# Causal masks moved off TensorE, score slots of one PSUM bank, and a new order of blocks in a fused attention and FP4 feed-forward kernel

## The edit

The masks of blocks 2 to 7 in the maxima are added by VectorE, in the same instruction as the reduction (one per head, where one for two heads was enough before). In blocks 0 to 5 the scores of the diagonal, all but those of the first pair, aren't masked; GpSimd sets their exponentials to zero instead. The banks of PSUM are dealt out anew: three score slots of one bank, one bank for the weighed sum, and four for maxima, feed-forward and projection, of which the planner takes whichever is free first. An exponential thus has at most 512 columns, and there are 384. The blocks come in another order, and the parameters of the planner's priorities are other ones. Attention rows of two head groups are packed by DMA into one tile of 128 rows, so that the projection needs 3 or 2 products for 4. The queries' layout lets the row of maxima land with one DMA instead of four; input loads, stores and slot loads are split and ordered by the planner.

```diff
-BLOCKS = ([(hg, qb) for hg in range(HGS - 2) for qb in range(QB)]
-          + [(hg, qb) for hg in range(HGS - 2, HGS) for qb in reversed(range(QB))])
+BLOCKS = ((0, 0), (1, 0), (0, 1), (1, 1), (2, 1), (2, 0), (3, 1), (3, 0))
-SCORE_SLOTS, PROB_STEPS = 2, 2
-
-EARLY_JOBS, EARLY_BANKS = ("x", "v"), 2
-LATE_JOBS, LATE_BANKS = ("gates", "xq", "wd", "gu", "h0", "h1", "down", "tile", "row", "even", "proj"), 3
+SCORE_BANKS, PROB_STEPS = 3, 2
+SIDES = HG * SHARE
+KEEP_BLOCKS = (0, 1, 2, 3, 4, 5)
+ADDED_BLOCKS = (2, 3, 4, 5, 6, 7)
+PAIRED = {(0, 0): (1, 0), (0, 1): (1, 1), (2, 1): (3, 1)}
+WO_ROWS = {(0, 1): 0, (2, 3): 1, (2,): 2, (3,): 3}
+BANKS = 8
+ACC_BANK = SCORE_BANKS
+LATE_BANKS = tuple(range(ACC_BANK + 1, BANKS))
+HALVED = 2
+def kept(b, pair):
+    return b in KEEP_BLOCKS and pair >= max(1, QT * BLOCKS[b][1])
+def masked(b, pair):
+    return pair >= QT * BLOCKS[b][1] and not kept(b, pair)
...
             def max_tile(job):
-                if first + keys == (j + 1) * PAIR:
+                if b not in ADDED_BLOCKS and first + keys == (j + 1) * PAIR:
                     for h in range(heads):
                         at = h * keys + j * PAIR - first
-                        mm = nc.tensor.matmul(bank[:, at:at + P], identb[:], futureb[:],
+                        mm = nc.tensor.matmul(bank[:, at:at + P], identb[:], futureb,
...
-            def score(n, b, at, pair, off, h):
+            def score(n, b, at, pair, off, side, h):
-                if n >= SCORE_SLOTS:
-                    pe.wait_ge(probs_ready, n - SCORE_SLOTS + 1)
+                if n >= SCORE_BANKS:
+                    pe.wait_ge(probs_ready, n - SCORE_BANKS + 1)
                 width = GROUP - off
-                bank = score_slot(n)
-                for side in range(SHARE):
-                    k0, q0 = pair * PAIR + side * P, qb * GROUP + off
-                    mm = nc.tensor.matmul(bank[:, side, 0:width], ks[s][0:ALL_ROWS, h, k0:k0 + P],
-                                          qs[s][0:ALL_ROWS, h, q0:q0 + width], start=True, stop=True)
-                    if side == 0 and pair >= QT * qb:
-                        mm = nc.tensor.matmul(bank[:, 0, 0:P], futureb[:], identb[:],
-                                              start=False, stop=True, skip_group_check=True)
+                bank = score_bank(n)
+                k0 = pair * PAIR + side * P
+                mm = nc.tensor.matmul(bank[:, 0:width], ks[s][0:ALL_ROWS, h, k0:k0 + P],
+                                      qs[s][0:ALL_ROWS, qb, h, off:off + width], start=True, stop=True)
+                if side == 0 and masked(b, pair):
+                    mm = nc.tensor.matmul(bank[:, 0:P], futureb, identb[:],
+                                          start=False, stop=True, skip_group_check=True)
                 mm.then_inc(score_full, 1)
 
             def weigh(step, b, at, pair, off):
-                pe.wait_ge(probs_ready, (step + 1) * HG)
+                pe.wait_ge(probs_ready, (step + 1) * SIDES)
+                if kept(b, pair):
+                    pe.wait_ge(probs_kept, keep_no["keep", b, at, pair, off, 0, HG - 1] + 1)
...
             def project(job):
-                for hg in hgs:
-                    mm = nc.tensor.matmul(job_bank(job)[:, 0:DIM], att[:, hg * QB + qb, t % QT * P:(t % QT + 1) * P],
-                                          woT[:, hg, :], start=(hg == hgs[0]), stop=(hg == hgs[-1]))
+                for rows in terms:
+                    mm = nc.tensor.matmul(job_bank(job)[:, 0:DIM], att[:, rows[0] * QB + qb, t % QT * P:(t % QT + 1) * P],
+                                          woT[:, WO_ROWS[rows], :], start=(rows == terms[0]), stop=(rows == terms[-1]))
...
-                nc.scalar.activation(prob[:, n % PROB_SLOTS, :, 0:width], score_slot(n)[:, :, 0:width],
+                nc.scalar.activation(prob[:, (step * HG + h) % PROB_SLOTS, side, 0:width], score_bank(n)[:, 0:width],
                                      ACT.Exp, scale=HEAD ** -0.5).then_inc(probs_ready, 1)
...
+            def keep(n, b, at, pair, off, side, h):
+                pool.wait_ge(probs_ready, n + 1)
+                mine = prob[:, (n // SIDES * HG + h) % PROB_SLOTS, side, 0:P]
+                nc.gpsimd.affine_select(out=mine, in_=mine, pattern=[[1, P]], compare_op=ALU.is_ge, fill=0.0, base=0,
+                                        channel_multiplier=-1).then_inc(probs_kept, 1)
...
             def reduce_tile(job):
+                if b in ADDED_BLOCKS and first + keys == (j + 1) * PAIR:
+                    dve.wait_ge(futures_set, 2)
+                    dve.wait_ge(consts_ready, 3)
+                    for h in range(heads):
+                        mine = job_bank(job)[:, h * keys:(h + 1) * keys]
+                        last = nc.vector.tensor_tensor_reduce(
+                            out=mine, in0=mine, in1=futures[:, GROUP - keys:GROUP], scale=1.0, scalar=MASK, op0=ALU.add,
+                            op1=ALU.max, accum_out=top[:, j % QT, h0 + h, c:c + 1])
+                    last.then_inc(bank_free[bank_of(job)], 1)
+                    return
...
             def place_row(b):
-                for h in range(HG):
-                    sp.dma_start(qs[hg][MASK_ROWS:ALL_ROWS, h, qb * GROUP:(qb + 1) * GROUP],
-                                 row[h * PARTS * QT:(h + 1) * PARTS * QT, b % 2, :]).then_inc(row_landed[b], 16)
+                sp.dma_start(qs[hg][MASK_ROWS:ALL_ROWS, qb, :, :], row[:, b % 2, :]).then_inc(row_landed[b], 16)
...
+            def pack_rows(b):
+                for h in range(HG):
+                    sp.dma_start(att_of(mate)[h * VW + HEAD:(h + 1) * VW, :], att_of(b)[h * VW:h * VW + HEAD, :]
+                                 ).then_inc(packed[b], 16)
```

More of the change, by code:

```diff
@@ L1 @@
+import itertools
 from contextlib import ExitStack
@@ L79, with __init__, add @@
 class Uses:
[L83 to L102, removed]
+    def __init__(self):
+        self.jobs, self.counts = {}, [0] * BANKS
+    def add(self, job, bank):
+        self.jobs[job] = bank, self.counts[bank]
+        self.counts[bank] += 1
     def place(self, job):
@@ L107, in total @@
     def total(self, bank):
-        return len([b for b, _ in self.jobs.values() if b == bank])
+        return self.counts[bank]
 LN_PARTS = ((0,), (1,), tuple(range(2, GROUPS)))
-BLOCKS = ([(hg, qb) for hg in range(HGS - 2) for qb in range(QB)]
-          + [(hg, qb) for hg in range(HGS - 2, HGS) for qb in reversed(range(QB))])
+BLOCKS = ((0, 0), (1, 0), (0, 1), (1, 1), (2, 1), (2, 0), (3, 1), (3, 0))
 LAST = len(BLOCKS) - 1
 LAST_BLOCK_OF = [max(b for b, (_, block) in enumerate(BLOCKS) if block == qb) for qb in range(QB)]
-SCORE_SLOTS, PROB_STEPS = 2, 2
@@ L123 @@
+BANKS_OF = {"x": (3, 4), "v": (3,), **{kind: LATE_BANKS for kind in (
+    "gates", "xq", "wd", "gu", "h0", "h1", "down", "tile", "row", "even", "proj")}}
+EARLY_USED = (3, 4)
 PROB_SLOTS = PROB_STEPS * HG
 POOL_KINDS = ("h", "down", "x", "gate")
[L128 to L133, removed]
@@ L153, in loads_of, with halves_of, att_rows, rows_in @@
 def loads_of(hg):
-    return LOADS + 2 * (EARLY_EXTRAS <= hg < SLOTS)
+    if hg < HALVED:
+        return LOADS
+    return LOADS_OF_STACK * (len(STACK) + (EARLY_EXTRAS <= hg < SLOTS))
+HALVED = 2
 ALL = "all"
+def halves_of(hg):
+    return range(QB) if hg < HALVED else (ALL,)
+def att_rows(qb):
+    first = [(a, b) for a, b in ((0, 1), (2, 3)) if PAIRED.get((a, qb)) == (b, qb)]
+    paired = [hg for pair in first for hg in pair]
+    return first + [(hg,) for hg in range(HGS) if hg not in paired]
+def rows_in(qb, part):
+    last = BLOCKS[LAST_BLOCK_OF[qb]][0]
+    return [rows for rows in att_rows(qb) if (last in rows) == bool(part)]
 QUANT = ([("gate", n) for n in range(len(GATE_PIECES))]
@@ L207, in make_plan, with add @@
     streams, step, releases = {}, {}, {}
-    def add(stream, name, engine, ns, *deps, first=1.0, lag=100.0, frees=None):
-        step[name] = (engine, ns, deps, first, lag)
+    def add(stream, name, engine, ns, *deps, first=1.0, lag=100.0, frees=None, moves=0.0):
+        step[name] = (engine, ns, deps, first, lag, moves)
         streams.setdefault(stream, []).append(name)
@@ L220, in act_ns, with bring @@
         return w * act_col + 95
[L223 to L227, removed]
+    def bring(stream, name, kb, *deps, first=0.05):
+        add(stream, name, "sp", 470.0, *deps, first=first, lag=1000.0, moves=dma_ns(kb))
+    bring("in", ("x_in", 0), 512)
+    bring("in", ("wqk_in",), 512)
+    bring("in", ("x_in", 1), 512)
+    bring("in", ("angles", 0), 512)
+    bring("in", ("x_in", 2), 512)
+    bring("in", ("angles", 1), 512)
+    bring("in", ("x_in", 3), 512)
+    bring("in", ("wv_in",), 256)
+    for g in range(2, GROUPS):
+        bring("angles", ("angles", g), 512, ("turn_q", g - 2), first=FIRST["angles"])
+    bring("gate_in", ("gate_in",), 1408, ("wv_in",), first=FIRST["gate_in"])
+    bring("down_in", ("down_in",), 704, ("gate_in",), first=FIRST["down_in"])
```

(73 more changed lines are left out.)

257 lines of the change are left out of this document (145 added, 112 removed).

## The computation

```python
xn = layernorm(x)                                  # x: 4 x 2048 x 256, float32
# attention: 16 heads of 16, rotary angles on q and k, causal
scores = einsum('bhqd,bhkd->bhqk', rope(q), rope(k)) / sqrt(16)
scores = where(causal, scores, finfo.min)
att = einsum('bhqk,bhkd->bhqd', softmax(scores), v) @ Wo.T
# feed-forward: every operand of a product is first rounded to FP4 by blocks of 16
scale = maximum(max(abs(block)) / 6, 1e-12)
q4(z) = GRID[searchsorted(MID, abs(z / scale))] * sign(z) * scale
ffn = q4(silu(q4(xn) @ q4(Wgate).T) * (q4(xn) @ q4(Wup).T)) @ q4(Wdown).T   # inner width 704
out = x + att + ffn
```

## The kernel as it stood

| | |
|---|---|
| median of 3 executions | 431.73 us (430.81 to 434.56) |
| profiled execution, its own time | 431.6 us |
| its span, slowest core (core 6) | 429.7 us |
| TensorE busy | 391.9 us (91%) |
| VectorE busy | 319.1 us (74%) |
| ScalarE busy | 227.4 us (53%) |
| GpSimd busy | 74.5 us (17%) |
| exponentials (ScalarE, L1158) | 192, 146.2 us |
| mask products (TensorE, L953 and L983) | 128, 25.5 us, and 128, 28.4 us |

### Profiler output for the unedited kernel

The page is one execution under the profiler, slowest core; times in us unless marked ns, Lnnn a source line. Parts: engine busy times, 40 slices in busy tenths (PEclk is TensorE's granted clock), DMA queues, the critical chain, the costliest instruction groups (busy, mean ns, idle before and its releaser), DMA issues. The chain is left out here.

```text
span 429.7 us, 6526 instructions; the slowest of 8 cores (421.8 to 429.7 us)
## 1 busy us (share of the span) xinstructions
PE 391.9 (91%) x2348; PEld 212.4 (49%) x2348; DVE 319.1 (74%) x585; ACT 227.4 (53%) x337; POOL 74.5 (17%) x84
## 2 busy tenths in 40 slices
PE   0698947998999999999999999999999999999997
PEld 0364736672343332344674234433445676668586
DVE  3697999639899988999989999988886127004744
ACT  1457533520361057577598674666475668754810
POOL 4036857100000010200321111010001012001220
PEclk9998866885587578889999999999999999999999
DMA  7999573792000000059940000000000000000002
GB/s 179 289 184 218 178 185 84 133 170 41 3 0 2 2 2 24 2 85 149 168 70 25 25 2 1 3 28 0 2 3 27 27 2 0 2 2 27 14 12 75
DMA packets 20100, 26.27 MB, mean 61 GB/s; under 512 B 3873, under 2 KB 16049, under 8 KB 19493
## 3 DMA queue, kind: packets, MB, share of 16 engines
q1 hardware_dynamic: 19190, 20.76, 20.7%
q10 hardware_dynamic: 815, 5.03, 7.2%
q0 software_dynamic: 64, 0.06, 0.2%
HBM read 19.93 MB, written 5.89 MB: 60 GB/s over the span
## 5 line engine op out<-in xcount | busy, mean ns | idle before, releaser
L1158 ACT ACTIVATE early<-banks 128x1024 f32<-128x1024 f32 (+3 forms) x192 | 146.2, 812 | 111.2 <-PE banks L980 110.0
L1395 DVE TENSOR_REDUCE top<-banks 128x1 f32<-128x512 f32 (+1 forms) x288 | 178.6, 683 | 19.5 <-PE banks L947 13.6
L947 PE MATMUL banks<-slot 104*128 104x512 bf16 (+1 forms) x240 | 88.0, 420 | 5.5 <-DVE top L1395 3.9
L980 PE MATMUL banks<-slot 107*128 107x512 bf16 (+3 forms) x288 | 76.7, 347 | 2.8 <-ACT early L1158 2.3
L996 PE MATMUL banks<-early,vs 128*32 128x512 f32 (+3 forms) x768 | 74.8, 508 | 0.0
L947 PEld LDWEIGHTS banks<-slot 104*128 104x128 bf16 x240 | 22.7, 103 | 54.7 <-issue 50.9
L980 PEld LDWEIGHTS banks<-slot 107*128 107x128 bf16 x288 | 26.8, 101 | 36.9 <-ACT early L1158 21.7
L911 PE MATMUL banks<-wguT,xqT 128*128 128x256 f32 (+1 forms) x192 | 41.1, 376 | 0.4 <-ACT xqT L1114 0.4
L911 PEld LDWEIGHTS banks<-wguT,xqT 128*128 128x128 f32 x192 | 36.3, 198 | 4.8 <-ACT xqT L1114 0.7
L996 PEld LDWEIGHTS banks<-early,vs 128*32 128x32 f32 x768 | 20.0, 111 | 33.5 <-issue 27.7
L983 PE MATMUL banks<-identb,futureb 128*128 128x128 bf16 x128 | 28.4, 224 | 0.0
(11 more groups left out here) (124 smaller groups left out, 454.4 us busy)
## 6 DMA issues: line engine op xcount, KB each, us to landing
early<-recips SPq DMA_DIRECT2D x7, 256.0 KB
k_parts<-early SPq DMA_DIRECT2D x6, 256.0 KB, 5.3
k_parts<-hT SPq DMA_DIRECT2D x6, 256.0 KB, 3.4
slot<-k_parts ACTq DMA_DIRECT2D x2, 768.0 KB, 10.6
slot<-in_w_gu SPq DMA_DIRECT2D x1, 1408.0 KB, 15.0
x_own<-in_x_own SPq DMA_DIRECT2D x4, 256.0 KB, 9.0
late<-in_x_oth SPq DMA_DIRECT2D x4, 256.0 KB, 10.6
early<-in_cos SPq DMA_DIRECT2D x4, 256.0 KB, 9.3
```

The source lines that it names most:

```text
L947: mm = nc.tensor.matmul(bank[:, h * keys:(h + 1) * keys], qs[s][0:MASK_ROWS, h0 + h, j * P:(j + 1) * P], ks[s][0:MASK_ROWS, h0 + h, first: ...
L980: mm = nc.tensor.matmul(bank[:, side, 0:width], ks[s][0:ALL_ROWS, h, k0:k0 + P], qs[s][0:ALL_ROWS, h, q0:q0 + width], start=True, stop=True)
L1158: nc.scalar.activation(prob[:, n % PROB_SLOTS, :, 0:width], score_slot(n)[:, :, 0:width], ACT.Exp, scale=HEAD ** -0.5).then_inc(probs_read ...
L1395: nc.vector.tensor_reduce(top[:, j % QT, h0:h0 + heads, c:c + 1], job_bank(job)[:, 0:heads * keys].rearrange("p (h c) -> p h c", h=heads), ...
```

## On the chip

The edit cost 3.6% of the run time.

The changed kernel takes 447.49 us (median of 10 runs) where the kernel before took 432.43 us in the same executions: a ratio of 1.0359, 95% interval 1.0332 to 1.0387. It is 15 us slower. Ratios leave out the executions in which one die ran slower at a lower clock than the other, while medians and ranges are over all.

A forecast was written before the change was run, and what follows sets the result against it. TensorE was taken to bound the stretch where attention and feed-forward run together, VectorE a near second. About 21 us off, less 5 for VectorE and 4 for unready exponentials, net 12: 432 becomes 420 us, range 406 to 434.

The forecast's parts named there:

- All of it lies on the engine that sets the end: Attention beside feed-forward: mask products and projection instructions leave TensorE, the bounding engine, so their saving shortens the kernel.
- 180 mask products at 0.06 us each: Masks of maxima (96 of 128) and scores (84 of 128) leave TensorE: 11 us off, 13 with the low-clock part.
- 5.5 us for the projection: On TensorE the projection goes from 64 to 40 instructions at 0.23 us: 5.5 us off.
- VectorE: forecast 5 us more: 24 more reductions and written-back reads add an estimated 5 us in VectorE's fullest stretch; most of that counts.
- ScalarE: forecast 32 us more work: 384 exponentials for 192: 0.17 x 192 = 32 us more ScalarE work, for which it has room.
- The charge of 4 us: TensorE's fixed order meets an exponential not yet done more often: 4 us added.
- The rival theory: TensorE waits for exponentials in every step, 21 us on the path: 438 us; slower by over 1% had chance 0.13.
- fit in its idle time: GpSimd's 84 selections of the scores' masks fit in its idle time; nothing charged in the sum.
- The early loads: Loads split and ordered anew, before 110 us: credited with 3 us off.

## Looking back

### Why the prediction was wrong

The forecast was 420 us, 12 us faster; 447.49 us was measured, 15 us slower than 432.43 us.

**The main cause: a few long waits of TensorE that the new order of work brought in.** The sum of the prediction counted work, and had no term for the time that small jobs take when they stand behind slow ones. The plan fixes ahead of time which job stands behind which on every engine and where the loads go. Moving a single instruction of GpSimd (the scaling of block 2's attention rows, which waited 31.65 us for a DMA with selections queued behind it, and those held a weighing for 7.6 us) took the kernel from 447.5 to 437.7 us. Keeping two rows of maxima clear of large loads as well, for which TensorE had waited 6.5 and 8.4 us, gave 426.8 us where before took 434.0 us on the same chip: by the ratios, from 1.036 through 1.010 to 0.985. Some of the last step is a better clock; on cores that were granted 0.93 or more of it, the kernels took 15.5 us more, 8.1 us more and 2.1 us less than before. No product of TensorE was changed in either. So the whole loss of 15 us was in the order of jobs and loads.

**"All of it lies on the engine that sets the end" was false.** This is the step by which the gain was to come. The prediction took 11 us off for 180 mask products at 0.06 us each, and 5.5 us for the projection, since TensorE was busy for 48 to 49 of 50 us. The price was right: TensorE's work at full clock fell by 14.9 us, and adding all mask products back made 9.7 us of it. But it made the kernel no slower: with the scaling put later, cores of equal clock took 428.6 us on average with the masks on TensorE, and 428.6 us without. TensorE's idle time fell by about 8 us instead. The busy share had hidden this idle time: before, TensorE did nothing for some 62 us, though it was busy for 91% of the span. A mask product is drawn as 0.22 us while the next one starts after 0.06 us, so short gaps between matmuls don't show. Who takes the gain back is open. VectorE is the nearest candidate, 44 to 48 of 50 us busy in each stretch of the kernel before from 110 to 310 us; but with the masks back TensorE stopped 2.8 us less for VectorE's reductions and 2.3 us less for exponentials, so neither explains it alone, and neither was tried by itself.

**The new work: VectorE priced right, ScalarE too high, TensorE's stops for it too low.** VectorE: forecast 5 us more; it was busy for 317.5 us with the masked reductions and for 312.6 us without. ScalarE: forecast 32 us more work; its exponentials took 162 us in place of 147.5 us, 15 us more. The forecast charged for all 192 old exponentials the 0.17 us that splitting one of 1024 columns costs, and only 96 had 1024. The charge of 4 us for TensorE meeting an exponential not yet done was too low: its stops for exponentials rose from 10 or 11 us to 23 to 25 us. Splitting the exponentials in the kernel before, with its slots of two banks kept, made them 14 to 15 us and the kernel about 3 us slower. TensorE's stops for VectorE's reductions fell by 9 us on average, where 5 us had been charged. Together the stops for the two engines rose by 4 us against 9 us charged, with neither part as forecast. The rival theory, TensorE waiting for exponentials in every step, had 438 us as its end: its waits did come, but with all of them still there the kernel took 426.8 us once the long waits were mostly gone, so they are not what made it slower than before.

**GpSimd's selections "fit in its idle time": by busy time yes, by order no.** It was busy for 22% of the span. What matters on an engine that works in a fixed order is what it waits for next, and the plan reckons 5.9 us for a pair of DMAs (two issues of 0.7 us and 4.5 us more) that took 12.2 and 8.75 us.

**Small DMAs are slow beside large ones.** The DMA of 8 KB of reciprocals took 12.2 us beside the loads of head group 3, and 1.4 us from issue to the next when those were put elsewhere; a row of 12 KB took 8.0 us beside the loads of head group 2. The small ones were issued by SyncE and the loads by ScalarE. The kernel before had such a slow DMA too, 6.5 us at 217.5 us beside its own loads, but TensorE waited for nothing behind it. The Trainium skill, DMA: Bandwidth & Descriptors, section "Issuing engines are not separate DMA queues", says that DMAs of different issuing engines run on the same 16 DMA engines and interleave there. By that rule the two figures for the reciprocals belong together, and the trace agrees, 12.2 against 1.4 us.

**The early loads, credited with 3 us, brought none.** Between 75 and 112 us TensorE did nothing for 12.3 us, 7.4 us before, with the wait of 6.9 us for the first row of maxima in it (slowest core of each kernel).

What stays open: how much of the gain that remains with the long waits mostly gone (1.5% by the ratio, 2.1 us at equal clock) comes from the projection's fewer products, how much from the fourth bank for maxima and feed-forward, and how much from the new order of blocks. Nor was it tried what removing the last long wait, 4.9 us for the row of maxima of block 0, would give.

### What to carry to other kernels

Before crediting work that is taken off the busiest engine, look for other engines that it stops for in the same stretch, and take the engine's true idle time from the distances between the starts of its instructions, not from its busy share. When a change reorders a plan that is fixed ahead of time, follow each small transfer and each job of a lightly loaded engine to the one that waits for it: ask which large load runs beside it and what stands in front of it in its queue. Loads have a window with two ends; put before small urgent DMAs they delay them, put too late they are waited for themselves (12.2 us here).

### What the runs showed that was not expected

- One instruction moved on an engine that is busy for 22% of the span changed the time by 9.8 us, 2.2%.
- 180 products of 128 columns, 9.7 us of TensorE's work at full clock, added to a TensorE that the page calls 87% busy, left the time as it was (428.6 us on average with and without, on cores that were granted 0.93 or more of the clock).
- Around a long wait TensorE's clock fell: in the trace it is at its lower level (1.2 GHz) for 10.2 us from 253.6 us on, in and after the wait from 251.9 to 259.5 us. The granted clock was 0.66 between 160 and 180 us and 0.84 between 240 and 260 us, around the second and third long wait, and 1.00 between 240 and 260 us in the kernel before and in the changed kernel with the scaling put later. Removing the wait of 7.6 us gave 9.8 us, which fits with such a loss on top of it.

```profile
160.00:180.00 20.00, 13.43 (x77) 4.72 (x74) 15.12 (x38) 4.49 (x15) 2.30 (x9) 0.66 0.46 86
...
240.00:260.00 20.00, 12.33 (x72) 4.13 (x76) 13.17 (x36) 9.65 (x20) 2.72 (x8) 0.84 0.23 62
```

- The masked reduction on VectorE is two instructions, 0.72 us for 512 columns and 0.14 us to read the accumulator, but the next one starts 0.65 us after the first. Plain reductions of 512 columns last 0.68 us each and start 0.60 us apart (four in 2.47 us), so the mask adds 0.05 us.

```profile
166.78 0.14 DVE L1493 DVE_READ_ACCUMULATOR2_ANT top<- 128x1 f32 x1
166.78 0.73 DVE L1493 CUSTOM_DVE_ANT_0 banks<-banks,futures 128x512 f32<-128x512 f32 x1
...
167.42 0.14 DVE L1493 DVE_READ_ACCUMULATOR2_ANT top<- 128x1 f32 x1
167.42 0.73 DVE L1493 CUSTOM_DVE_ANT_0 banks<-banks,futures 128x512 f32<-128x512 f32 x1
```
